# Output projection of the third attention from split weights and split contexts, last residual and store in two halves, and a new table of steps with both x loads first

## The chip, the cores and the metric

The kernel runs on 8 cores of one Trainium2 chip, each with the same program on its own two batches. The metric is the device time of the slowest core in microseconds. PE stands for TensorE, DVE for VectorE, ACT for ScalarE, POOL for GpSimd and SP for SyncE.

## The reference

Two transformer blocks in sequence, on x of 16 batches x 128 tokens x 512 features (fp32). Layer 0 is self attention, cross attention on an encoder state, and an MLP; layer 1 is cross attention on the same encoder state and an MLP. There are 16 heads of 32 features.

```python
ln = layernorm(x); q, k, v = split(ln @ w_qkv + b_qkv)
x = x + merge(softmax(mask(q k^T / sqrt(32))) v) @ w_ao + b_ao      # attention 1
ln = layernorm(x); q = ln @ w_q + b_q; k, v = split(ctx @ w_kv + b_kv)
x = x + merge(softmax(mask(q k^T / sqrt(32))) v) @ w_co + b_co      # attention 2
x = x + gelu(layernorm(x) @ w1 + b1) @ w2 + b2                      # first MLP, 512 -> 2048 -> 512
...                                  # layer 1: q from layernorm(x), k and v from ctx
x = x + merge(attention) @ cproj_w + cproj_b                        # attention 3
x = x + gelu(layernorm(x) @ fc_w + fc_b) @ proj_w + proj_b          # second MLP
```

## The kernel before

All work of a core is a list of named steps, `SCHEDULE` (line 59), written as a table of words. Each engine walks the same list in the same order and does the steps that concern it; semaphores join the engines. So the place of a word in the table sets the order on every engine's queue, and a step that waits holds all that its engine has behind it. A star behind a word gives part of the step to another engine (a weight difference, a normalisation, a bias add or the low part of a norm to POOL in place of DVE; a turned tile to DVE in place of ACT).

The words, with g for the attention (0, 1, 2), l for the residual, b for the batch and c or i for a chunk of 128:

- G: a load issued by SP. Gx is x of one batch, Ge the encoder state with all column vectors (560 KB), Gw a 256 KB weight chunk to be split (a ring of 10), Gh a 256 KB weight chunk used whole (a ring of 8), Gr a bias row, Gm and Gk masks.
- W: a weight chunk is rounded to fp32r by ACT (`w_hi`, line 609) and its difference made by DVE (line 736) or POOL (line 874). A product of split operands is then three fp32r matmuls, hi hi, lo hi and hi lo, against one fp32 matmul (two records in the trace) of whole operands.
- C: the encoder state is split. K, Q, V: keys, queries, values; K1 uses whole weights and the raw encoder state (line 460), the others split ones (lines 447 to 452, 467 to 469). P: queries of attentions 2 and 3 from whole weights.
- S: scores. M: mask and minimum per head (DVE). E: exponential (ACT, line 640). R: reciprocal and normalisation. T: tile turned by PE and copied out. A: context of a tile, copied to `ctx_t` by DVE (line 809). O: output projection, one fp32 product per batch and chunk from `ctx_t` and a whole weight (line 557).
- X: residual add (line 710) and statistics (DVE), with the inverse root on POOL. N: normalised rows. B: bias of the next residual. Z: the rows turned by PE, scaled and shifted by ACT and DVE and, for the norms ahead of split products, split on DVE or POOL.
- H, J: hidden chunk of an MLP, GELU on ACT, split on DVE (lines 842, 844) into a ring of 8. J does it per batch from whole weights. F: one chunk's share of the second product (split).

PSUM has four banks for scores and hidden chunks and four for everything else, given out in table order. Before the table PE does 14 matmuls on an identity. After it SP stores the two batches as their last residual is done.

Around the change the table of before runs, on PE: K1.3 K1.0 Z0.1 K1.2 Z0.0 K1.1, then the eight steps of K0 and Q0, S0.0 and the values. In the third attention, after P2.0, the end on PE is T2.7 O2.1.0 A2.6 A2.7 O2.1.1 Z4.0 O2.1.2 O2.1.3 J1.0.0 J1.1.0 J1.2.0 F1.0.0 F1.1.0 F1.2.0 Z4.1 J1.3.0, and on DVE X4.1 J1.0.0 WH1.8 J1.1.0 J1.2.0 N4.1 Z4.1.

Of the kernel before, what the change touches and what calls it, by code (L numbers as in the profile page):

```python
# [48 lines left out]
def steps_of(table):  # L49
# [15 lines left out]
    T0.0 Gw24 Gw25 R0.1 T0.1 R0.2* M0.4 Gh13 R0.3* Gh14 Gh15 V0.1.3 A0.0 M0.5 A0.1 M0.6 E0.4 R0.4* T0.2 T0.3 A0.2
    A0.3 E0.5 M0.7 R0.5* Gw26 WV2.0 E0.6 R0.6* E0.7 O0.0.0 O0.0.1 O0.0.2 O0.0.3 X1.0 Gr4 V1.0.2 V1.0.3 T0.4 N1.0
    WV2.2 T0.5 WK2.1* Gw27 A0.4 Z1.0 A0.5 R0.7 T0.6* P1.0 B1.0 T0.7 S1.0 M1.0 E1.0 A0.6 A0.7 M1.1 M1.2 E1.1 E1.2
    Gr5 O0.1.0 O0.1.1 Gh16 R1.0* O0.1.2 O0.1.3 X1.1 R1.1 N1.1 V1.1.0 V1.1.1 V1.1.2 T1.0 M1.3 K2.1 A1.0 WK2.3* Z1.1
    WK2.2 E1.3 R1.2* V1.1.3 B1.1 WH0.1 T1.1 WK2.0 R1.3* P1.1 A1.1 WH0.0 T1.2 WV2.1 Gr6 S1.1 M1.4 T1.3 A1.2 E1.4
    K2.2 Gr7 M1.5 M1.6 A1.3 V2.0.0 M1.7 E1.5 D2 Gw28 Gw29 R1.4* R1.5* O1.0.0 O1.0.1 O1.0.2 O1.0.3 X2.0 E1.6 WH0.7  # L70
    WV2.3 E1.7 R1.6 R1.7* K2.3 N2.0 WH0.2* Gw30 Gw31 Gh17 Gh18 Gh19 Gh20 Gw32 Gw33 K2.0 T1.4 T1.5 WH0.4* V2.0.1
    A1.4 Gh21 Gh22 Gw34 B2.0* Gw35 A1.5 Z2.0* O1.1.0 T1.6 T1.7 WH0.6* Gw36 A1.6 O1.1.1 A1.7 Gh23 O1.1.2 O1.1.3
    X2.1 N2.1 V2.1.0 Gw37 Gw38 V2.0.2 V2.0.3 V2.1.1 Z2.1 V2.1.2 WH0.8 V2.1.3 Gw39 Gw40 WH0.3 Gw41 WF0.0* Gw42 Gw43
    Gw44 Gw45 Gw46 Gw47 WF0.1 H0.0 WH0.5 H0.1 WH0.9 H0.2 WF0.4* WF0.3* H0.3 B2.1* H0.4 H0.5 H0.6 H0.7 WF0.6 Gw48
# [922 lines left out]
```

## Time and profile before

| | us |
|---|---|
| median of 3 runs | 230.41 (229.69 to 230.85) |
| the profiled execution | 231.46 |
| its span on the slowest core (core 2) | 229.7 |
| spans of the eight cores | 225.7 to 229.7 |
| PE busy on core 2 | 211.9 (92%) |
| DVE, ACT, POOL busy | 167.9, 131.1, 80.1 |

The profile is of one execution, on the slowest core unless another is named; times run from that core's first instruction. Starts and busy times are in us. Matmuls are pipelined, so that the step from one start to the next tells what a matmul costs in a row, and the printed length also holds its latency. The name behind an arrow in brackets is what ended the engine's idle time.

### The profile page before, as it was taken

What the parts mean: (1) busy time and instruction counts of PE and PEld (TensorE: products, weight loads), DVE (VectorE), ACT (ScalarE), POOL (GpSimd) and SP (SyncE); (2) the same over time, 40 slices, a digit from 0 to 9 for tenths busy, and PEclk for the clock granted to TensorE, in tenths of its full rate; (3) what the DMA queues carried; (4) which work ended last, traced back from release to release, by engine and by line L of the source; (5) the groups of instructions that cost most, each with busy time, mean ns of one, the idle gap of its engine ahead of it and who ended that gap; (6) DMA issues with size and microseconds to landing.
All of it is one profiled execution on the core that took longest, in us unless ns stands there. A gap on an engine that the chain in (4) does not pass through costs nothing.

```text
span 229.7 us, 4734 instructions; the slowest of 8 cores (225.7 to 229.7 us)
## 1 busy us (share of the span) xinstructions
PE 211.9 (92%) x1564; PEld 174.9 (76%) x1564; DVE 167.9 (73%) x497; ACT 131.1 (57%) x385; POOL 80.1 (35%) x73
## 2 busy tenths in 40 slices
...
PEclk9959999999999999999999999999999999999999
...
GB/s 151 281 315 224 216 307 259 267 1 0 3 46 284 178 222 237 89 200 303 282 76 198 207 256 97 40 4 0 187 0 92 187 55 228 174 93 0 4 0 91
DMA packets 18312, 33.62 MB, mean 146 GB/s; under 512 B 2160, under 2 KB 2288, under 8 KB 18288
## 3 DMA queue, kind: packets, MB, share of 16 engines
...
HBM read 32.78 MB, written 0.52 MB: 145 GB/s over the span
## 4 chain that ended last, share of the span: by engine, by line
PE 62%; DVE 20%; ACT 6%; DMA 4%; issue 4%; POOL 2%; SPq 1%; DVEq 0%; ACTq 0%
PE m_bank L460 9%; PE m_bank L467 7%; PE m_bank L468 7%; PE m_bank L469 7%; PE s_bank L447 6%; PE s_bank L452 6%; PE s_bank L449 6%; DVE probs L780 5%; ACT probs L640 5%; DMA w_whole<-in_whole 4%; DVE probs L775 4%; PE s_bank L460 2%; PE m_bank L566 2%; PE m_bank L452 2%; PE m_bank L449 2%
## 5 line engine op out<-in xcount | busy, mean ns | idle before, releaser
L874 POOL TENSOR_TENSOR w_lo<-w_stage,w_hi 128x512 fp32r<-128x512 f32 x33 | 47.1, 1440 | 56.5 <-ACT w_hi L609 56.5
L609 ACT ACTIVATE w_hi<-w_stage 128x512 fp32r<-128x512 f32 x84 | 49.1, 625 | 15.0 <-PE s_bank L452 10.0
L736 DVE TENSOR_TENSOR w_lo<-w_stage,w_hi 128x512 fp32r<-128x512 f32 x51 | 41.3, 830 | 9.3 <-ACT w_hi L609 9.1
L640 ACT ACTIVATE probs<-probs,mn 128x128 f32<-128x128 f32 x96 | 37.2, 391 | 5.4 <-DVE mn L780 5.4
L882 POOL TENSOR_TENSOR probs<-probs,rsum 128x512 f32<-128x512 f32 x16 | 17.1, 1075 | 46.5 <-DVE rsum L788 46.5
L467 PE MATMUL m_bank<-w_hi,h_hi 128*128 128x512 f32 x64 | 25.3, 396 | 1.5 <-DVE h_lo L844 1.2
L676 ACT ACTIVATE probs<-s_bank,enc_cols 128x256 f32<-128x256 f32 (+1 forms) x36 | 15.6, 448 | 18.4 <-PE s_bank L452 16.8
L842 DVE CAST h_hi<-probs 128x256 fp32r<-128x256 f32 (+1 forms) x36 | 17.3, 481 | 11.0 <-ACT probs L676 10.9
L468 PE MATMUL m_bank<-w_lo,h_hi 128*128 128x512 f32 x64 | 25.0, 391 | 0.0
L469 PE MATMUL m_bank<-w_hi,h_lo 128*128 128x512 f32 x64 | 24.9, 390 | 0.0
L557 PE MATMUL m_bank<-w_whole,ctx_t 128*128 128x512 f32 x48 | 23.0, 604 | 0.0
L844 DVE TENSOR_TENSOR h_lo<-probs,h_hi 128x256 fp32r<-128x256 f32 (+1 forms) x36 | 19.3, 536 | 1.2
L664 ACT ACTIVATE src_tmp<-m_bank,enc_cols 128x128 f32<-128x128 f32 x20 | 8.0, 454 | 20.1 <-PE m_bank L566 20.1
L640 ACT ACTIVATION_READ_ACCUMULATOR probs<-probs,mn 128x1 f32 x96 | 18.2, 190 | 0.0
L447 PE MATMUL s_bank<-src_hi,w_hi 128*128 128x256 f32 x112 | 18.1, 284 | 0.0
L452 PE MATMUL s_bank<-src_lo,w_hi 128*128 128x256 f32 x112 | 18.0, 283 | 0.0
L449 PE MATMUL s_bank<-src_hi,w_lo 128*128 128x256 f32 x112 | 18.0, 283 | 0.0
L447 PEld LDWEIGHTS s_bank<-src_hi,w_hi 128*128 128x128 f32 x112 | 15.9, 191 | 1.0 <-DVE src_hi L827 0.4
L780 DVE CUSTOM_DVE_ANT_0 probs<-probs,masks_add 128x128 f32<-128x128 f32 x64 | 15.4, 296 | 0.6
L452 PEld LDWEIGHTS s_bank<-src_lo,w_hi 128*128 128x128 f32 x112 | 15.5, 192 | 0.0
L449 PEld LDWEIGHTS s_bank<-src_hi,w_lo 128*128 128x128 f32 x112 | 15.4, 192 | 0.0
L652 ACT ACTIVATE probsT<-m_bank 128x512 f32<-128x512 f32 x20 | 11.4, 593 | 6.9 <-PE m_bank L532 6.9
...
## 6 DMA issues: line engine op xcount, KB each, us to landing
w_stage<-in_weights SPq DMA_DIRECT2D x84, 256.0 KB, 4.5
w_whole<-in_whole SPq DMA_DIRECT2D x28, 256.0 KB, 6.6
rows<-in_rows SPq DMA_DIRECT2D x8, 256.0 KB, 7.9
...
x<-in_x SPq DMA_DIRECT2D x2, 256.0 KB, 6.4
out<-x SPq DMA_DIRECT2D x2, 256.0 KB, 2.0
...
```

Of the source, the lines that this page charges most:

```text
L447: nc.tensor.matmul(dst, w_hi[:, w, block(c)], hi[:, c, :], start=(c == 0), stop=False)
L449: nc.tensor.matmul(dst, w_lo[:, w, block(c)], hi[:, c, :], start=False, stop=False)
L452: last = nc.tensor.matmul(dst, w_hi[:, w, block(c)], lo[:, c, :], start=False, stop=(c == KC - 1))
L460: last = nc.tensor.matmul(dst, w_whole[:, w, block(c)], src[:, c, tokens], start=(c == 0), stop=(c == KC - 1))
L467: nc.tensor.matmul(dst, hi, w_hi[:, w, :], start=first, stop=False)
L468: nc.tensor.matmul(dst, hi, w_lo[:, w, :], start=False, stop=False)
L469: return nc.tensor.matmul(dst, lo, w_hi[:, w, :], start=False, stop=final)
L609: nc.scalar.activation(w_hi[:, n % SLOTS, :], w_stage[:, n % STAGES, :], ACT.Copy).then_inc(w_hi_done, 1)
L640: e = nc.scalar.activation(part, part, ACT.Exp, bias=mn[:, t, j:j + 1], scale=-1.0, accum_out=sums[:, t, j:j + 1])
L736: nc.vector.tensor_tensor(w_lo[:, n % SLOTS, :], w_stage[:, n % STAGES, :], w_hi[:, n % SLOTS, :].bitcast(F32), ALU.subtract).then_inc(w_l ...
L780: nc.vector.tensor_tensor_reduce(out=tile[:, batch(j)], in0=(tile if g < 2 else src)[:, batch(j)], in1=add, scale=1.0, scalar=BIG, op0=ALU ...
L874: nc.gpsimd.tensor_tensor(w_lo[:, n % SLOTS, :], w_stage[:, n % STAGES, :], w_hi[:, n % SLOTS, :].bitcast(F32), ALU.subtract).then_inc(w_l ...
```

## The change

WHOLE loses ("O", 2): the four chunks of the third attention's output projection are now loaded, rounded and split as the others (WO2.0 to WO2.3, 88 split chunks in place of 84, 24 whole ones in place of 28). The contexts of that attention are split by DVE in two operations, into the first four places of the hidden ring, and each projection step is three fp32r products. The very last residual (`LAST`, step X5.1) is added in two halves of 256 features, each stored for itself. The table is new throughout. SP's queue now begins with both x loads, the encoder and three whole weights. On PE the head is Z0.0 K1.3 K1.0 Z0.1 K1.2, then Q0 and K0, S0.0 and K1.1. M0.7 and R0.6 stand behind X1.0 and N1.0 in place of ahead of them; Z1.1, P1.1 and S1.1 stand ahead of T1.1, T1.2, A1.1 and V1.1.3. B3.0 stands ahead of X3.1, the J1.x.0 steps come together ahead of Z4.1, and N4.1 directly behind X4.1. Of the split chunks 40 have their difference on POOL (33 before), of the bias adds 6 (4), of the Z 4 (3).

```diff
-WHOLE = [("K", 1), ("O", 0), ("P", 1), ("O", 1), ("P", 2), ("O", 2), ("J", 0), ("J", 1)]
+WHOLE = [("K", 1), ("O", 0), ("P", 1), ("O", 1), ("P", 2), ("J", 0), ("J", 1)]
...
-    Gx0 Gw0 X0.0 Ge0 C0.1 D1 Gw1 Gh0 Gx1 WQ0.0 C0.2 Gh1 Gw2 Gh2 Gh3 Gw3 Gw4 Gw5 Gw6 X0.1 Gm0 Gw7 Gw8 Gr0 Gw9 C0.3
-    C0.0 N0.1 Gw10 Gw11 WK0.3 K1.3 WK0.1 Gr1 N0.0 K1.0 Gw12 Gw13 Gw14 Z0.1* K1.2 Z0.0 WK0.2 Gw15 D0 WQ0.1 Gh4 Gh5
...
-    T2.5* O2.0.2 R2.6 R2.7* WF1.1* O2.0.3 A2.4 X4.0 A2.5 T2.6 T2.7 O2.1.0 N4.0 A2.6 A2.7 Gw69 O2.1.1 Gw70 WF1.0
-    WH1.5 Z4.0* O2.1.2 O2.1.3 WH1.7 X4.1 Gw71 Gw72 J1.0.0 WH1.8 J1.1.0 J1.2.0 F1.0.0 F1.1.0 WH1.6* N4.1 F1.2.0
...
+    Gx1 Gx0 X0.1 X0.0 Ge0 N0.0 Gh0 Gh1 Gh2 D1 C0.0 Gw0 Gw1 Z0.0* K1.3 N0.1 Gw2 Gw3 Gw4 Gw5 Gw6 WK0.3 WQ0.2* K1.0
+    Z0.1 Gw7 WQ0.0 WK0.0 WK0.2 Gw8 Gw9 Gw10 Gw11 WK0.1* WV0.1 Gr0 Gr1 C0.1 K1.2 WV1.0* WQ0.1* Gw12 Gw13 Gw14 Gm0
...
+    T2.3 O2.0.1 E2.6 M2.7 E2.7 A2.2 A2.3 O2.0.2 O2.0.3 R2.5 Gw69 R2.6 T2.4 R2.7* T2.5 WF1.0* T2.6 X4.0 A2.4 A2.5
+    T2.7 A2.6 O2.1.0 O2.1.1 N4.0 WH1.6 A2.7 Z4.0* Gw70 O2.1.2 O2.1.3 X4.1 N4.1 J1.0.0 J1.1.0 J1.2.0 J1.3.0 Z4.1*
...
+LAST = SUMS[-1]
+HALVES = [slice(0, D // 2), slice(D // 2, D)]
...
+        ctx_hi, ctx_lo = h_hi[:, 0:KC, :], h_lo[:, 0:KC, :]
...
+            for n, half in enumerate(HALVES):
+                sp.wait_ge(sum_done, len(RESIDUALS) + n)
+                sp.dma_start(out[LAST[2]][:, half], x[:, LAST[2], half]).then_inc(stored, 16)
+            sp.wait_ge(stored, 16 * (NB + 1))
...
+                if ("O", g) not in WHOLE:
+                    rows_product(m_bank(("O", g, b))[:], CHUNK["O", g, c], ctx_hi[:, c, batch(b)],
+                                 ctx_lo[:, c, batch(b)], c == 0, c == KC - 1).then_inc(o_full, 1)
+                    return
...
+                if step == LAST:
+                    for half in HALVES:
+                        nc.vector.tensor_tensor(x[:, b, half], m_bank((kind, g, b))[:, half], x[:, b, half], ALU.add)\
+                            .then_inc(sum_done, 1)
+                    return
...
+                bank = m_bank(("T", g, i))
+                nc.vector.tensor_copy(ctx_hi[:, c, batch(b)], bank[:, 0:S]).then_inc(ctx_hi_done, 1)
+                dve.wait_ge(ctx_hi_done, CTX_SPLIT.index(step) + 1)
+                nc.vector.tensor_tensor(ctx_lo[:, c, batch(b)], bank[:, 0:S], ctx_hi[:, c, batch(b)].bitcast(F32),
+                                        ALU.subtract).then_inc(ctx_done, 1)
```

## Rows read from the trace of the kernel before

**Rows 1.** Spans of the cores and mean granted clock of their TensorE.

```profile
core 2: 229.7 us, clock 0.984
core 5: 225.7 us, clock 1.000
```

**Rows 2.** Page, part 2: granted clock, tenths of full speed, in 40 slices.

```profile
PEclk9959999999999999999999999999999999999999
```

**Rows 3.** Timeline of PE, core 2, head: start, length, engine, line, operation, [idle before].

```profile
12.51 6.07 PE L460 MATMUL m_bank<-enc_cols,w_whole 128*128 128x256 f32 x16 [4.94 <-DMA w_whole<-in_whole]
...
18.85 1.89 PE L460 MATMUL m_bank<-enc_cols,w_whole 128*128 128x256 f32 x8
...
21.02 1.89 PE L460 MATMUL m_bank<-enc_cols,w_whole 128*128 128x256 f32 x8
22.56 0.83 PE L447 MATMUL m_bank<-src_hi,w_hi 128*128 128x256 f32 x4
```

**Rows 4.** Timeline of PE, core 5, head.

```profile
9.88 1.97 PE L460 MATMUL m_bank<-enc_cols,w_whole 128*128 128x256 f32 x8 [3.43 <-DMA w_whole<-in_whole]
...
18.46 0.74 PE L447 MATMUL m_bank<-src_hi,w_hi 128*128 128x256 f32 x4
```

**Rows 5.** Timeline of SP's queue, core 2: fourth and fifth transfer, start and length of issue.

```profile
2.10 0.43 SPq L387 DMA_DIRECT2D w_stage<-in_weights  x1
2.57 0.43 SPq L392 DMA_DIRECT2D w_whole<-in_whole  x1
```

**Rows 6.** DMA issues: size, us to landing, issued from 2.0, 2.5 and 226 us on.

```profile
w_stage<-in_weights SPq DMA_DIRECT2D x1, 256.0 KB, 8.4
...
w_whole<-in_whole SPq DMA_DIRECT2D x1, 256.0 KB, 9.8
...
out<-x SPq DMA_DIRECT2D x1, 256.0 KB, 2.0
```

**Rows 7.** Busy us by stretch: PE, weight load, DVE, ACT, POOL; clock, DMA share, GB/s.

```profile
34.98:57.00 22.02, 20.16 (x180) 14.09 (x184) 20.97 (x98) 18.46 (x76) 8.37 (x8) 1.00 0.40 133
57.00:104.79 47.79, 46.12 (x377) 33.06 (x374) 38.27 (x139) 29.91 (x103) 17.37 (x16) 1.00 0.52 160
104.79:150.25 45.46, 45.46 (x294) 41.48 (x294) 33.23 (x56) 22.36 (x44) 18.52 (x13) 1.00 0.60 176
150.25:177.33 27.08, 24.56 (x249) 17.65 (x248) 22.71 (x109) 21.96 (x84) 8.99 (x9) 1.00 0.18 52
177.33:189.41 12.08, 10.55 (x80) 9.46 (x80) 10.44 (x24) 7.47 (x17) 3.47 (x3) 1.00 0.42 132
189.41:226.55 37.14, 37.10 (x231) 33.25 (x230) 22.63 (x44) 14.10 (x29) 14.15 (x10) 1.00 0.24 82
```

**Rows 8.** Timeline of PE, core 2, from the last two O2 steps to Z4.1.

```profile
175.61 1.88 PE L557 MATMUL m_bank<-w_whole,ctx_t 128*128 128x512 f32 x4
...
182.64 0.50 PE L467 MATMUL m_bank<-w_hi,h_hi 128*128 128x512 f32 x1 [1.17 <-DVE h_lo L844]
...
183.44 0.40 PE L467 MATMUL m_bank<-w_hi,h_hi 128*128 128x512 f32 x1
...
184.13 0.60 PE L566 MATMUL m_bank<-ident,z 128*128 128x128 f32 x4
```

**Rows 9.** Timeline of DVE, core 2: a context copy, two differences, the last residual.

```profile
163.71 0.25 DVE L809 COPY ctx_t<-m_bank 128x128 f32<-128x128 f32 x1
...
180.14 0.29 DVE L844 TENSOR_TENSOR h_lo<-probs,h_hi 128x128 fp32r<-128x128 f32 x1
...
181.21 1.38 DVE L844 TENSOR_TENSOR h_lo<-probs,h_hi 128x128 fp32r<-128x128 f32 x1
...
226.55 0.69 DVE L710 TENSOR_TENSOR x<-m_bank,x 128x512 f32<-128x512 f32 x1 [1.35 <-PE m_bank L469]
```

**Rows 10.** Timeline of POOL, core 2, beside the longer difference.

```profile
181.18 1.26 POOL L874 TENSOR_TENSOR w_lo<-w_stage,w_hi 128x512 fp32r<-128x512 f32 x1 [0.57 <-ACT w_hi L609]
```

More of the change, by code:

```diff
@@ L65 @@
[L65 to L74, printed above, removed]
@@ new lines @@
+    WF0.6 Gw53 Gw54 H0.9 H0.10 F0.3.0 F0.4.0 WF0.7 H0.11 F0.4.1 WF0.11* WH0.13 WF0.10* WF0.15 F0.5.1 F0.6.1 Gh19
+    WF0.12 WO2.3 WF0.9* F0.5.0 H0.12 Gh20 WO2.0* Gh21 H0.13 F0.6.0 Gh22 F0.7.0 WF0.8* Gw55 Gw56 H0.14 F0.7.1 H0.15
+    F0.8.0 Gw57 Gw58 Gw59 F0.9.0 WF0.14 F0.10.0 Gw60 F0.11.0 F0.12.0 Gw61 WF0.13 WH1.5 F0.13.0 Gw62 Gw63 F0.14.0
+    WO2.1 F0.15.0 X3.0 N3.0 F0.8.1 F0.9.1 F0.10.1 F0.11.1 F0.12.1 WO2.2 WH1.7* Z3.0 F0.13.1 WF1.2* B3.0 F0.14.1
+    F0.15.1 X3.1 N3.1 P2.0 WF1.1* Z3.1 S2.0 M2.0 E2.0 Gw64 M2.1 M2.2 E2.1 R2.0* M2.3 R2.1 P2.1 E2.2 E2.3 T2.0*
@@ new lines @@
+    T2.1* R2.2* S2.1 M2.4 A2.0 E2.4 B3.1* M2.5 O2.0.0 R2.3* R2.4* Gw65 M2.6 Gw66 A2.1 E2.5 Gw67 Gh23 Gw68 T2.2
+    T2.3 O2.0.1 E2.6 M2.7 E2.7 A2.2 A2.3 O2.0.2 O2.0.3 R2.5 Gw69 R2.6 T2.4 R2.7* T2.5 WF1.0* T2.6 X4.0 A2.4 A2.5
+    T2.7 A2.6 O2.1.0 O2.1.1 N4.0 WH1.6 A2.7 Z4.0* Gw70 O2.1.2 O2.1.3 X4.1 N4.1 J1.0.0 J1.1.0 J1.2.0 J1.3.0 Z4.1*
+    WH1.4 F1.0.0 WH1.12* WH1.9* F1.1.0 WF1.3 Gw71 Gw72 Gw73 J1.0.1 F1.2.0 WF1.5 J1.1.1 J1.2.1 Gw74 J1.3.1 WH1.13
+    H1.4 WF1.4* Gw75 WH1.10 WH1.8 Gw76 H1.5 F1.0.1 F1.1.1 F1.2.1 WF1.7* Gw77 B4.0* WF1.11* H1.6 H1.7 WH1.11* Gw78
@@ L89 @@
+    Gw79 F1.3.1 F1.4.1 WF1.10* F1.5.1 Gw80 H1.8 H1.9 Gw81 H1.10 WH1.15* Gw82 F1.3.0 F1.4.0 B4.1 F1.5.0 Gw83 WF1.6*
+    H1.11 WH1.14* WF1.8 WF1.12 H1.12 F1.6.0 Gw84 WF1.14 F1.7.0 H1.13 WF1.9* F1.6.1 H1.14 F1.8.0 F1.9.0 Gw85
+    F1.10.0 F1.11.0 Gw86 WF1.15* F1.7.1 F1.12.0 WF1.13 H1.15 F1.8.1 F1.9.1 F1.10.1 F1.13.0 F1.14.0 F1.15.0 X5.0
+    F1.11.1 F1.12.1 F1.13.1 F1.14.1 F1.15.1 X5.1 Gw87
 """)
@@ L158 @@
 SUMS = order("X")
+LAST = SUMS[-1]
+assert not SCHEDULE or SHARES[-1] == ("F", 1, HC - 1, LAST[2])
+HALVES = [slice(0, D // 2), slice(D // 2, D)]
 RESIDUALS = [s for s in SUMS if s[1]]
```

45 lines of the change are left out of this document (24 added, 21 removed).

## The prediction

> **What bounds the kernel now.** I read the spans of the cores first, because the time is that of the slowest. Core 2 takes 229.7 us and core 5 takes 225.7 us with the same program, 4.0 us apart [rows 1]. The PE timelines of the two say where that lies. The unbroken stream of rounded products for Q0 and K0 (first matmul of line 447) starts at 22.56 us on core 2 [rows 3] and at 18.46 us on core 5 [rows 4], 4.1 us apart. What is left to the end is 207.1 us on core 2 (229.7 - 22.56) and 207.2 us on core 5 (225.7 - 18.46). So the end of the head decides the span one for one, and the reader should look there first.
>
> In the head PE waits for a transfer: its first K1 step starts at 12.51 us on core 2 and 9.88 us on core 5, in both because the first whole weight had to land [rows 3, 4]. That weight is the fifth transfer in SP's queue, issued at 2.57 us [rows 5], and took 9.8 us to land, that is until 12.37 us [rows 6]. Then the clock: the slice from 11.5 to 17.2 us ran at 0.5 of full speed [rows 2], so 1.2 GHz, after an idle of 4.94 us; the first two K1 steps took 6.07 us on core 2, while core 5, whose clock stayed at 1.000 for the whole span, took 1.97 us for one [rows 1, 3, 4].
>
> After the head I read busy time by stretch [rows 7]. PE works 45.46 of 45.46 us in the first MLP (H0, F0) and 37.10 of 37.14 in the second: bound by PE, with nothing to win but work taken away. The first attention leaves PE idle for 1.86 us (22.02 - 20.16), the second for 1.67 (47.79 - 46.12), the third for 2.52 (27.08 - 24.56), the start of the second MLP for 1.53 (12.08 - 10.55). In the third attention DVE is busy 22.71 and ACT 21.96 of 27.08 us, so PE is not its bound.
>
> **Loads in the head.** Before, the queue is x0, weight, encoder, weight, whole weight. After, it is x1, x0, encoder, whole weight: the whole weight is fourth, and the bytes ahead of it are 256 + 256 + 560 KB, those that were ahead of the second weight. That one was issued at 2.10 us and took 8.4 us, until 10.5 us [rows 5, 6]. So K1.3 starts 1.9 us sooner on core 2 (12.37 - 10.5). Ends: 0 if its landing hangs on one late DMA engine and not on its place, 2.6 if core 2 comes to where core 5 is (12.51 - 9.88). I take 1.9. The weights that move back come 7th and later; ACT can round them only after K1.3 is evicted, and K0/Q0 need them after three K1 steps, so those steps hide them; without that cover each place in the queue costs between 0.43 us (one issue [rows 5]) and 1.9 us (the fourth landing to the fifth [rows 6]).
>
> **Order in the head.** Before, four K1 steps and two Z stand ahead of the Q0/K0 stream; after, three K1 steps, with Z0.0 put in front of them all, in time in which PE waits anyway, since both x loads land first. One K1 step with one Z takes 2.17 us (21.02 - 18.85 [rows 3]): the stream starts 2.17 us sooner. Z0.1 stays ahead of one last K1 step, which covers its eviction as before.
>
> **The clock in the head.** Core 2's two slow K1 steps cost 6.07 us against about 3.9 at core 5's clock (2 x 1.97): 2.1 us. PE's wait shrinks to some 2.6 us (from 7.57, which is 12.51 - 4.94, to 10.6, less Z0.0), so the fall may be shorter or not come; on no row can I see which. I take 0, ends 2.1 us gained and 2.1 lost (should the third step be slow as well).
>
> **K1.1 comes back.** It moves behind S0.0, 1.89 to 1.97 us of PE [rows 3, 4] in a stretch with 1.86 us of idle PE [rows 7], where DVE is busy 20.97 of 22.02 us; and M0.7 with R0.6 leaves DVE's queue ahead of X1.0. I take 0; if PE has no hole in the right place, +1.9.
>
> **Second attention.** Its work is the same, its order not: X1.1 comes one M earlier, but P1.1 and S1.1 now come before T1.1, T1.2, A1.1 and V1.1.3, so that less PE work is left to cover the norm ahead of Z1.1. I take +0.5; ends -1.7 (all idle gone) and +1.7 (idle doubled).
>
> **O2 from split weights.** Each of the 8 steps was one fp32 product, two of them 1.88 us, so 0.94 each [rows 8]; three rounded products take 0.69 (184.13 - 183.44, up to the next instruction [rows 8]). That is 8 x 0.25 = 2.0 us of PE less. Added: four chunks through ACT, DVE and POOL in the first MLP, where ACT is busy 22.36 and DVE 33.23 of 45.46 us [rows 7]: hidden by PE, 0; without cover up to 1.26 us each (a difference on POOL [rows 10]). Added too: a second operation per context, ahead of which DVE waits for its own copy. A copy takes 0.25 us and a 128x128 difference 0.29 [rows 9], so 8 x 0.3 = 2.4 us of DVE in the third attention; behind the waiting DVE stand the M2 steps, and ACT's exponentials behind these. Against it B3.0, one normalisation, one turned copy and one weight difference leave DVE there, about as much. The end of this stage is the last context, O2.1.2 and O2.1.3, then J1.0.0: two steps are 0.5 us shorter. I take -0.5; ends -2.0 and +2.4.
>
> **N4.1 ahead of J1.** Before, DVE does J1.0.0, WH1.8, J1.1.0 and J1.2.0 between X4.1 and N4.1, and one difference in there took 1.38 us instead of 0.29; PE waited 1.17 us for it and Z4.1 came only at 184.13 us [rows 8, 9]. After, N4.1 follows X4.1 directly and J1.3.0 comes ahead of Z4.1 on PE, so the 1.53 us of idle there [rows 7] go. I take -1.5; ends 0 and -1.53.
>
> **A rule weighed.** The row of 1.38 us runs beside a POOL difference from 181.18 us that lasts 1.26 us, and ends 0.15 us after it [rows 9, 10]. The Trainium skill, SBUF — State Buffer, "Who interferes with whom", says that a DVE instruction with two SBUF inputs and a GpSimd one that reads SBUF exclude each other for the whole instruction. The trace agrees, and by that rule the new context difference, which reads PSUM and one SBUF tile, is not held. The new table gives POOL 10 more operations (40 weight differences for 33, 6 bias adds for 4, 4 Z for 3); that is a rival below.
>
> **Last residual in halves.** The add took 0.69 us [rows 9]. Two halves end about 0.1 us later, and SP issues two transfers at 0.43 us each [rows 5], the second some 0.2 us later than the one before; a store takes 2.0 us to land [rows 6]. If that were bytes alone, a half would take 1.0. I take +0.2; ends -0.8 and +0.6. By the Trainium skill, DMA: Bandwidth & Descriptors, "Anatomy of one DMA", about 2.0 us is fixed (fitted there on transfers that GpSimd issues) and the rest goes by bytes; an estimate by that page puts the term near -0.1 us.
>
> **The sum.** -1.9 - 2.17 + 0 + 0 + 0.5 + 0 - 0.5 - 1.5 + 0 + 0.2 = -5.4 us. The profiled execution took 231.46 us, 1.8 us more than its span of 229.7 and 1.05 more than the median of the runs, 230.41. It would come out at 226.1; the median at 225.0.
>
> **Rivals.** (a) *The clock stays up* in the head on the slowest core too: 2.1 us more, 222.9 us. For it speaks core 5; against it that core 5 alone shows it, after an idle of 3.43 us. (b) *Only the head pays*: K1.1 is not covered (+1.9) and the two late gains (-0.5, -1.5) go into ACT's exponentials or waits for DVE: -5.4 + 1.9 + 2.0 = -1.5, 228.9 us. For it speak the full DVE and ACT of the attentions. (c) *The whole weight lands no sooner*, as the slowest DMA engine sets it: -5.4 + 1.9 = -3.5, 226.9 us. (d) *Both (b) and (c)*: +0.4, 230.8 us, no change. (e) *POOL becomes the bound*, slower: each of the 10 added POOL operations that meets a DVE difference on the path holds it for 1.09 us (1.38 - 0.29). Five use up the gain (5.4 / 1.09), from the seventh the kernel is slower by over 0.5%; all ten give 230.41 - 5.4 + 10.9 = 235.9 us. Against it: POOL is busy 8.37, 17.37 and 8.99 us in the attentions [rows 7], and the MLPs, where many of the ten lie, have DVE to spare.
>
> **How the numbers follow.** Forecast 0.55, (a) 0.15, (b) 0.14, (c) 0.07, (d) 0.05, (e) 0.04. Forecast, (a), (b) and (c) are faster by over 0.5% (below 229.26 us; 0.5% is about what a measurement of this kernel can tell from no change): 0.91, less 0.01 for the upper side of (b). The range of 222.2 to 228.6 us takes in (a), (c), the head's ends and part of (b); it leaves out (d), (e) and the upper half of (b).
>
> **What would show it.** K1.3 starts near 10.6 us and the Q0/K0 stream near 18.5 us on the slowest core, and the span is that start plus about 206 us. Z0.0 is done before K1.3. Z1.0 comes no later after S0.0 than now. In the third attention X4.0 no longer waits behind a context, N4.1 follows X4.1, and PE has no idle between O2.1.3 and H1.4. The last store lands no sooner after the last matmul. I am wrong if the fourth transfer lands after 12 us, if the Q0/K0 stream has holes waiting for weights, or if DVE differences above 1 us stand on the chain of waits in the attentions.

## The result, and the profile after

The changed kernel takes 242.14 us (median of 4 runs, 241.27 to 242.43), the kernel before beside it 230.05 us: a ratio of 1.0522, 95% interval [1.0461, 1.0584], so 5% slower where 2.3% faster was forecast. The profiled execution took 242.43 us, 1.7 us more than its span. The first view to read is again the spans of the cores.

```profile
core 0: 239.2 us, clock 0.873
core 1: 238.9 us, clock 0.873
core 2: 224.7 us, clock 1.000
core 3: 224.9 us, clock 0.992
core 4: 239.4 us, clock 0.873
core 5: 240.7 us, clock 0.868
core 6: 221.0 us, clock 1.000
core 7: 223.1 us, clock 0.992
```

Four cores took 221.0 to 224.9 us, below all eight of before [rows 1]. The other four took 238.9 to 240.7 us, and they come as neighbours: 0 with 1, 4 with 5. The page of core 5, the slowest, tells what they have in common: part 2, the granted clock, and the shares of part 4, the chain. The last line is the chain of core 2 of before.

```profile
PEclk9998888888888888888888888888869999999999
...
PE 89%; DVE 4%; DMA 3%; issue 2%; SPq 1%; ACT 0%; DVEq 0%
...
PE 62%; DVE 20%; ACT 6%; DMA 4%; issue 4%; POOL 2%; SPq 1%; DVEq 0%; ACTq 0%
```

From the fourth slice on, for some two thirds of the span, the clock stands at 8 tenths, a level that is neither of the two (1.2 and 2.4 GHz are 0.5 and 1.0 in these rows) and that no row of before shows [rows 2]. PE rises from 62% of the chain before to 89%. Busy time by stretch, on core 0 and then on core 6 (PE, weight load, DVE, ACT, POOL; clock, DMA share, GB/s):

```profile
12.00:14.00 2.00, 2.00 (x13) 1.75 (x13) 1.16 (x3) 1.60 (x4) 0.67 (x2) 1.00 1.05 316
14.00:16.00 2.00, 2.00 (x12) 1.61 (x11) 1.69 (x4) 2.00 (x6) 0.80 (x1) 0.88 1.04 325
16.00:18.00 2.00, 2.00 (x17) 2.00 (x17) 2.00 (x3) 1.91 (x6) 1.34 (x1) 0.81 1.02 352
...
175.00:176.00 1.00, 0.60 (x3) 0.54 (x3) 0.95 (x6) 1.00 (x6) 0.70 (x1) 0.85 0.00 0
...
16.00:18.00 2.00, 2.00 (x19) 2.00 (x18) 1.97 (x4) 2.00 (x5) 1.34 (x1) 1.00 0.96 315
```

The clock goes to 0.81 between 14 and 16 us and back to 1.0 between 175 and 176 us. In the clock record of the trace the four cores go to 0.8125 at 14.5 to 15.0 us, the two of a pair some 0.2 us apart (each counted from its own first instruction), and leave it at 175.6 to 177.1 us; core 5 then runs at 0.5 for another 3.4 us. Single executions of the kernel before show the level too, and every one of the changed kernel does; so the ratios below are made from executions without it, except those of the unchanged new kernel, while the medians are of all executions.

The same view by stage, for before (core 2), after at full clock (core 6) and after at 0.81 (core 0). The stages are: from the first rounded product of Q0/K0 to Z2.1, to Z3.0, to Z3.1, to Z4.0, to the end of the last matmul.

```profile
22.56:102.74 80.18, 76.08 (x640) 57.29 (x639) 67.63 (x241) 55.84 (x192) 31.75 (x28) 1.00 0.51 165
102.74:147.72 44.98, 44.98 (x289) 40.83 (x290) 34.26 (x58) 23.13 (x45) 18.52 (x13) 1.00 0.66 191
147.72:153.82 6.10, 6.10 (x47) 5.70 (x47) 3.00 (x7) 1.95 (x5) 0.81 (x2) 1.00 0.02 4
153.82:175.18 21.36, 18.84 (x211) 12.92 (x210) 18.39 (x99) 19.10 (x77) 8.18 (x8) 1.00 0.19 58
175.18:226.51 51.33, 49.80 (x317) 43.87 (x315) 35.11 (x71) 23.28 (x49) 17.62 (x13) 1.00 0.29 93
```

```profile
14.74:94.88 80.14, 76.75 (x647) 58.43 (x647) 66.73 (x239) 57.95 (x197) 37.98 (x33) 1.00 0.59 180
94.88:140.76 45.88, 45.24 (x290) 40.86 (x291) 39.41 (x66) 26.19 (x51) 16.76 (x12) 1.00 0.73 224
140.76:146.85 6.09, 6.09 (x46) 5.69 (x46) 4.21 (x9) 2.67 (x7) 3.67 (x4) 1.00 0.45 133
146.85:168.57 21.72, 18.78 (x216) 13.92 (x215) 18.98 (x103) 19.30 (x77) 9.09 (x9) 1.00 0.06 22
168.57:217.97 49.40, 49.13 (x322) 44.18 (x318) 37.21 (x66) 22.75 (x47) 21.46 (x16) 1.00 0.25 77
...
15.13:105.93 90.80, 88.12 (x647) 67.83 (x647) 67.88 (x238) 58.07 (x197) 37.42 (x33) 0.81 0.55 157
105.93:157.33 51.40, 50.95 (x290) 46.41 (x290) 39.97 (x66) 26.32 (x51) 16.54 (x12) 0.81 0.72 200
157.33:164.48 7.15, 7.15 (x46) 6.74 (x45) 3.60 (x8) 2.59 (x7) 3.85 (x4) 0.81 0.41 112
164.48:186.70 22.22, 19.81 (x216) 15.21 (x214) 19.01 (x103) 19.51 (x77) 8.76 (x9) 0.90 0.06 14
186.70:236.10 49.40, 49.13 (x322) 44.19 (x318) 37.23 (x66) 22.76 (x47) 21.48 (x16) 1.00 0.31 80
```

Two comparisons stand in these rows. Core 0 against core 6, the same program in the same execution: 0.81 costs 10.66 us in the first two attentions, 5.52 in the first MLP, 1.06 and 0.50 behind it, 17.7 us in all, and nothing once the clock is back. Core 6 against before: at full clock the new stages take 203.23 us where the old ones took 203.95, and they begin at 14.74 us where core 2 of before began at 22.56 and its best core at 18.46 [rows 3, 4]. PE's timeline of the head shows why, on core 6 and then on core 0:

```profile
8.78 3.69 PE L472 MATMUL m_bank<-enc_cols,w_whole 128*128 128x256 f32 x16 [0.85 <-DMA w_whole<-in_whole]
12.31 0.60 PE L582 MATMUL m_bank<-ident,z 128*128 128x128 f32 x4
12.74 1.89 PE L472 MATMUL m_bank<-enc_cols,w_whole 128*128 128x256 f32 x8
14.74 0.74 PE L459 MATMUL m_bank<-src_hi,w_hi 128*128 128x256 f32 x4
15.32 0.64 PE L461 MATMUL m_bank<-src_hi,w_lo 128*128 128x256 f32 x4
15.80 0.64 PE L464 MATMUL m_bank<-src_lo,w_hi 128*128 128x256 f32 x4
...
15.79 0.70 PE L461 MATMUL m_bank<-src_hi,w_lo 128*128 128x256 f32 x4
16.32 0.70 PE L464 MATMUL m_bank<-src_lo,w_hi 128*128 128x256 f32 x4
```

K1.3 starts at 8.78 us (8.78 to 9.91 on the eight cores) behind a wait of 0.85 us, where before it waited 4.94 or 3.43 [rows 3, 4]. Two K1 steps take 3.69 us at full clock and took 6.07. Four products of 256 columns take 0.48 us from start to start at full clock (15.80 - 15.32) and 0.53 at 0.81 (16.32 - 15.79).

Core 6 is the best core, however. On core 2, also at full clock, the stream starts only at 18.30 us, and on core 3 at 18.44. ACT and PE of core 2:

```profile
15.33 1.29 ACT L625 ACTIVATE w_hi<-w_stage 128x512 fp32r<-128x512 f32 x2 [3.43 <-DMA w_stage<-in_weights]
...
18.30 0.74 PE L459 MATMUL m_bank<-src_hi,w_hi 128*128 128x256 f32 x4 [1.91 <-DVE src_hi L855]
```

ACT waits 3.43 us for a split weight to land, and the turned tiles of Z0.1 stand behind this rounding in its queue, so PE waits for them at the start of the stream. On core 6 ACT's waits for weights ahead of Z0.1 come to 0.50 us.

### The profile page after: what moved, and what is told of

Same layout as the page of the kernel before. It is cut to its first block, busy times and chain, and to the rows that moved or that the text cites. A ratio compares the mean times of both kernels' runs of the same rounds, so it can differ in the third digit from the quotient of the medians.

```text
span 240.7 us, 4772 instructions; the slowest of 8 cores (221.0 to 240.7 us)
## 1 busy us (share of the span) xinstructions
PE 228.0 (95%) x1572; PEld 191.6 (80%) x1572; DVE 174.4 (72%) x499; ACT 135.3 (56%) x390; POOL 92.9 (39%) x83
## 4 chain that ended last, share of the span: by engine, by line
PE 89%; DVE 4%; DMA 3%; issue 2%; SPq 1%; ACT 0%; DVEq 0%
PE m_bank L472 11%; PE m_bank L479 10%; PE m_bank L481 9%; PE m_bank L480 9%; PE m_bank L573 7%; PE s_bank L464 6%; PE s_bank L461 6%; PE s_bank L459 6%; PE m_bank L544 5%; PE s_bank L533 3%; PE m_bank L557 3%; DMA w_whole<-in_whole 3%; PE s_bank L472 3%; PE m_bank L459 3%; PE m_bank L464 3%; PE m_bank L461 3%
## 5 line engine op out<-in xcount | busy, mean ns | idle before, releaser
L902 POOL TENSOR_TENSOR w_lo<-w_stage,w_hi 128x512 fp32r<-128x512 f32 x40 | 56.1, 1414 | 47.3 <-ACT w_hi L625 47.1
L625 ACT ACTIVATE w_hi<-w_stage 128x512 fp32r<-128x512 f32 x88 | 50.9, 623 | 14.5 <-PE s_bank L464 7.6
L757 DVE TENSOR_TENSOR w_lo<-w_stage,w_hi 128x512 fp32r<-128x512 f32 x48 | 44.3, 949 | 4.5 <-ACT w_hi L625 4.4
L479 PE MATMUL m_bank<-w_hi,h_hi 128*128 128x512 f32 x72 | 30.6, 425 | 1.8 <-issue 1.2
L480 PE MATMUL m_bank<-w_lo,h_hi 128*128 128x512 f32 x72 | 29.8, 413 | 0.0
L481 PE MATMUL m_bank<-w_hi,h_lo 128*128 128x512 f32 x72 | 29.7, 413 | 0.0
L870 DVE CAST h_hi<-probs 128x256 fp32r<-128x256 f32 (+1 forms) x36 | 16.3, 454 | 11.6 <-ACT probs L692 11.6
L472 PE MATMUL m_bank<-src_tmp,w_whole 128*128 128x128 f32 x128 | 18.0, 310 | 0.5 <-DVE src_tmp L848 0.5
L479 PEld LDWEIGHTS m_bank<-w_hi,h_hi 128*128 128x128 f32 x72 | 14.6, 202 | 5.0 <-issue 2.1
L472 PEld LDWEIGHTS m_bank<-src_tmp,w_whole 128*128 128x128 f32 x128 | 17.5, 223 | 1.1 <-ACT src_tmp L680 0.8
L573 PE MATMUL m_bank<-w_whole,ctx_t 128*128 128x512 f32 x32 | 18.3, 714 | 0.0
L668 ACT ACTIVATE probsT<-m_bank 128x512 f32<-128x512 f32 x21 | 11.9, 597 | 10.5 <-PE m_bank L544 10.3
L481 PEld LDWEIGHTS m_bank<-w_hi,h_lo 128*128 128x128 f32 x72 | 14.6, 203 | 3.2
```

Of the source, the lines that this page charges most:

```text
L472: last = nc.tensor.matmul(dst, w_whole[:, w, block(c)], src[:, c, tokens], start=(c == 0), stop=(c == KC - 1))
L479: nc.tensor.matmul(dst, hi, w_hi[:, w, :], start=first, stop=False)
L480: nc.tensor.matmul(dst, hi, w_lo[:, w, :], start=False, stop=False)
L481: return nc.tensor.matmul(dst, lo, w_hi[:, w, :], start=False, stop=final)
L573: nc.tensor.matmul(m_bank(("O", g, b))[:], ctx_t[:, c, batch(b)], w_whole[:, w, :], start=(c == 0), stop=(c == KC - 1)).then_inc(o_full, 1)
L625: nc.scalar.activation(w_hi[:, n % SLOTS, :], w_stage[:, n % STAGES, :], ACT.Copy).then_inc(w_hi_done, 1)
```

## Experiments

The question is what sets 0.81 off; a second one is what each term of the sum was worth. The expectations number the theories as they came up. Theory 1 is that neither core of a pair loses its clock in the head, 1b the same behind an idle, 2 that something else in the new table sets it off, whatever the clock did in the head, 3 that both cores begin K1.3 early at full clock, 4 that it belongs to one chip, 5 that it takes a pause between warm-up and K1.3 with the clock kept up.

The level is counted by pairs: a pair of neighbouring cores (0 and 1, and so on) in one execution counts where the mean clock of both is below 0.96.

| steps, loads | warm-up matmuls | pairs at 0.81 |
|---|---|---|
| before | 14 | 5 of 300 |
| new (result, e5) | 14 | 28 of 44 |
| new (e7) | 20 | 8 of 12 |
| new (e4; e8 with whole O2) | 28 | 0 of 8; 6 of 28 |
| new (e13) | 36 | 2 of 24 |
| new (e15, e18; e17) | 5 | 0 of 24, 2 of 24; 3 of 24 |
| new (e1; e11, e12) | 0 | 0 of 16; 3 of 24, 6 of 24 |
| new steps, old loads (e3) | 14 | 0 of 8 |
| old steps, new loads (e9) | 14 | 3 of 28 |
| new, split weights held back (e10; e14 filled) | 14 | 3 of 48; 7 of 52 |
| new, K1.3 late (e16) | 20 | 1 of 24 |
| old (e6; e2) | 24; 36 | 3 of 36; 0 of 32 |

**Once more (e5).** The kernel as it is.

> The new kernel unchanged, timed against the kernel before in five rounds. Theory 1b (0.81 comes where both cores of a neighbouring pair, 0 with 1, 2 with 3, 4 with 5, 6 with 7, keep full clock through an idle of PE ahead of K1.3 and then start K1.3 together): most executions have at least one such pair and take 239 to 243 us, and in each execution the pairs at 0.81 are those of which neither core's clock fell. Theory 4 (0.81 was a state of the chip on which the new kernel was first timed): no core shows it here and the time is 222 to 226 us.

241.87 us over 7 executions, ratio 1.0518 [1.0499, 1.0538], and in the profiled one all eight cores at 0.871 to 0.873 with spans of 238.4 to 239.8 us. All 11 executions of the new kernel had at least one such pair. Theory 1b comes close here: of the 16 pairs without the level, 15 have a core with a mean clock of 0.983 to 0.992, as after a fall to 0.5, and in one both cores kept 1.0. Theory 4 falls as well: pairs at the level came up on each of the four chips that the runs met.

**The warm-up taken away or made longer (e1, e4, e13).**

```diff
-WARM = 14
+WARM = 0        # e1; 28 in e4, 36 in e13
```

> The new kernel with the 14 matmuls on the identity left out, so that PE comes cold into its first K1 step. Theory 1 (the granted clock of 0.81 comes where both cores of a neighbouring pair went from the warm-up into the Q0/K0 stream without a fall of the clock): no core shows 0.81, K1.3 and K1.0 take some 5 to 6 us at half clock, the Q0/K0 stream starts near 17 us on all cores and the time is 224 to 228 us. Theory 2 (0.81 comes from something else in the new table, whatever the clock did in the head): four to six cores show 0.81 again and the time is 240 us or more.

226.39 us, ratio 0.9885 [0.9832, 0.9938]; spans 222.2 to 224.3 us, no pair at 0.81. One number in the head turns 5% slower into 1% faster. K1.3 starts as early (8.9 to 10.3 us), but runs at half clock until 11.4 to 14.0 us.

> The new kernel with 28 in place of 14 matmuls on the identity: PE is busy from the warm-up until K1.3, no core's clock falls in the head. Theory 1: all eight cores show 0.81, time 240 to 243 us. If 0.81 were a matter of chance or of the chip's place, half the cores would show it, as in the new kernel.

225.1 us in two executions, ratio 0.9808 [0.9754, 0.9862]; no pair. PE has no pause ahead of K1.3 on five of the eight cores and waits 0.51 to 1.07 us on three, and K1.3 starts at 9.86 to 11.56 us.

> The new kernel with 36 warm-up matmuls, so that PE has no pause before K1.3, which then starts at 11.3 to 12 us, late and at full clock on every core. Theory 5 (0.81 needs a pause after the warm-up in which the clock stays up on both cores) and theory 3 (it needs an early K1.3) both expect at most 2 of 28 pairs at 0.81. Time without it: stream near 17 to 17.6 us, span 223.5 to 224, so 225.3 to 225.8 us. If a third of the pairs or more are at 0.81, both fall.

227.08 us, ratio 0.9882 [0.9854, 0.991]; 2 of 24 pairs, both in one execution. The warm-up now ends at 11.6 to 12.8 us and itself delays K1.3, to 11.85 to 13.04 us, more than I had written.

**A warm-up just short of K1.3 (e7).** WARM = 20.

> The new kernel with 20 matmuls on the identity: the warm-up ends near 8.3 us, Z0.0 follows, and K1.3 starts at 9 to 10 us after an idle of well under 1 us, at full clock on all cores. Theory 3: 0.81 on most pairs, as K1.3 starts before 9.8 us, 239 us or more. Theory 1b: 0.81 on few pairs or none, since the idle is nearly gone, 222 to 226 us.

241.78 us, 8 of 12 pairs. On the four cores that went to 0.81 in the profiled execution PE waited at most 0.69 us ahead of K1.3, and on core 3 the view shows no wait between Z0.0 and K1.3, so a long idle isn't the cause. In this execution the pairs at 0.81 had both K1.3 at 8.76 to 9.50 us; in the two others one core began at 10.11 or 10.14.

**The old kernel with a warmer head (e2, e6).** WARM = 36 and 24 in the kernel before.

> The kernel before with 36 in place of 14 matmuls on the identity, so that PE is busy until the first whole weight lands near 12 us and its clock does not fall. Theory 1: both cores of pairs show 0.81 from some 20 us on, and the time is 240 to 245 us, with the old table and the old projection. Theory 2, or theory 3 (0.81 comes where the Q0/K0 stream starts before about 15.5 us, since this one starts at 18 us or later): no core shows 0.81 and the time is 226 to 229 us, as core 5 had it in the profile of the kernel before.

229.77 us, ratio 1.0008 [0.9988, 1.0028], no pair of 32, though in the profiled execution no core's clock fell in the head. Theory 1 falls as it was put.

> The kernel before with 24 matmuls on the identity: the warm-up ends near 9.5 us, then PE idles 1 to 3 us until K1.3 at 10 to 12.5 us, and the clock should fall on few cores. Theory 1b: pairs show 0.81 and executions take 240 us or more, with the old table. Theory 3 (0.81 comes where K1.3 starts before some 9.8 us, or the Q0/K0 stream before 15.5 us): no core shows 0.81, 226 to 229 us.

229.88 us, ratio 0.9984 [0.9963, 1.0006], 3 of 36 pairs, while in 20 pairs both cores kept full clock through the head without it. So 1b is no rule either.

**Loads and order apart (e3, e9).** e3 takes the old head of SP's queue into the new table, e9 the new one into the old table.

```diff
-    Gx1 Gx0 X0.1 X0.0 Ge0 N0.0 Gh0 Gh1 Gh2 D1 C0.0 Gw0 Gw1 Z0.0* K1.3 N0.1 Gw2 Gw3 Gw4 Gw5 Gw6 WK0.3 WQ0.2* K1.0
+    Gx0 Gw0 Ge0 Gw1 Gh0 Gx1 X0.1 X0.0 N0.0 Gh1 Gw2 Gh2 D1 C0.0 Z0.0* K1.3 N0.1 Gw3 Gw4 Gw5 Gw6 WK0.3 WQ0.2* K1.0
```

```diff
-    Gx0 Gw0 X0.0 Ge0 C0.1 D1 Gw1 Gh0 Gx1 WQ0.0 C0.2 Gh1 Gw2 Gh2 Gh3 Gw3 ...
+    Gx1 Gx0 X0.0 Ge0 C0.1 D1 Gh0 Gh1 Gh2 Gw0 Gw1 WQ0.0 C0.2 Gw2 Gh3 Gw3 ...
```

> The new kernel with the first nine loads of SP's queue in nearly the old order (x0, weight, encoder, weight, whole weight, x1, whole weight, weight, whole weight) and Z0.0, K1.3 as in the new table. K1.3 starts 10 to 12.5 us, after a longer idle of PE, so that the clock falls on most cores. Theories 1 and 3: 0.81 on none or on one pair, time 224 to 228 us where it is on none. Theory 2: 0.81 on four to six cores, over 240 us.

> The kernel before with one edit: SP's first words in the new order (x1, x0, encoder, three whole weights, then the split chunks); the order of all other steps is the old one. K1.3 should start near 9 us instead of 10 to 12.5. Theory 3 (the third level of 0.81 comes where both cores of a pair begin K1.3 early at full clock, whatever else the program does): at least a third of the pairs of cores show a mean granted clock near 0.87, and the time is some 243 to 246 us. Rival (the level comes from something else in the new table, such as the Z0.0 ahead of K1.3, three K1 steps in place of four, or the other engines' work in the head): no pair, and the loads alone are worth 1 to 2 us, so 228 to 229 us against 229.8.

Each half alone is slower than before: 232.25 us, ratio 1.012 [1.006, 1.0179], and 232.69 us, ratio 1.0105 [1.0066, 1.0143]. PE's timeline in the head, of e3 and then of e9, both core 0:

```profile
14.40 1.12 PE L582 MATMUL m_bank<-ident,z 128*128 128x128 f32 x4 [7.46 <-DVE z L741]
15.31 5.65 PE L472 MATMUL m_bank<-enc_cols,w_whole 128*128 128x256 f32 x16
```

```profile
9.75 5.38 PE L460 MATMUL m_bank<-enc_cols,w_whole 128*128 128x256 f32 x16 [1.91 <-DMA w_whole<-in_whole]
16.87 0.66 PE L566 MATMUL m_bank<-ident,z 128*128 128x128 f32 x4 [1.73 <-DVE z L720]
```

With the old loads Z0.0, in front of K1.3, waits 7.46 us, since the new table has DVE take x1 first, and x1 is the sixth transfer again; with the old steps K1.3 is early (9.06 to 10.41 us), but Z0.1 holds PE for want of z. In both profiled executions the clock falls to 0.5 in the head, in e3 on all eight cores and in e9 on seven. 0.81 came on 0 of 8 and 3 of 28 pairs: neither half of the change has it as the whole does.

**Transfers held back, PE broken or not (e10, e14), and K1.3 late behind a pause (e16).**

```diff
                 if step[0] == "G":
+                    if step[1:] == ("w", 0):
+                        sp.wait_ge(c_full, nth(COLUMNS, ("K", 1, 3)))
                     loads[step[1]](step[2])
...                                                        # e14 has this too, on PE
+                    if step == ("K", 1, 2):
+                        for _ in range(FILL):              # FILL = 14
+                            nc.tensor.matmul(s_banks[S_BANKS - 1][:, 0:S], ident[:], ident[:], start=True, stop=True)
```

> The new kernel, but SP waits for the end of K1.3 before it issues the first split chunk, so that K1.3 starts as early as before (9 to 9.9 us, full clock) and the DMA queues are nearly quiet from the landing of the third whole weight to about 13 us. The stream of Q0 and K0 then waits for weights and starts about 4 us later, near 19 to 20 us. If the early K1 steps alone set the level of 0.81: it comes as in the new kernel, on a third or more of the pairs, and the time is 244 to 247 us. If it takes the heavy transfers beside the first matmuls, or matmuls without a pause from K1.3 on: no pair, and about 229 to 230 us.

> As e10 (SP holds the split chunks back until K1.3 is done, so transfers pause from about 10 to 12 us), with 14 identity matmuls, some 2.8 us, behind K1.2 so that PE does not stop between K1.2 and the stream. If transfers beside the first K1 steps are what sets 0.81 off: at most 4 of 28 pairs, as in e10, and about 230 us. If it is an unbroken PE after the pause: most of the pairs whose clock does not fall, so over 10 of 28, and 244 to 247 us.

230.66 and 230.54 us, ratios 1.0025 [1.0, 1.005] and 1.0019 [0.9994, 1.0045]: what the head gained goes into waits for weights. The stretches of core 2, of e10 and then of e14:

```profile
10.00:12.00 2.00, 2.00 (x11) 1.77 (x10) 1.33 (x4) 0.34 (x2) 0.95 (x1) 1.00 0.03 10
16.00:18.00 2.00, 0.12 (x1) 0.12 (x2) 1.12 (x4) 1.26 (x4) 1.27 (x1) 1.00 0.87 243
```

```profile
10.00:12.00 2.00, 2.00 (x11) 1.74 (x11) 1.15 (x3) 0.47 (x1) 1.12 (x1) 1.00 0.02 7
16.00:18.00 2.00, 2.00 (x20) 2.00 (x19) 0.09 (x2) 1.79 (x5) 1.09 (x1) 1.00 0.81 264
```

K1.3 was as early (8.79 to 10.12 us in e10) and at full clock, but transfers ran at 0 to 18 GB/s from 10 to 12 us in place of 242 to 370 on the cores of the new kernel. The level fell from 28 of 44 pairs to 3 of 48 with PE idle behind K1.2, and stayed rare, 7 of 52, with PE busy throughout. An early K1.3 is not enough by itself, nor an unbroken PE. The edit changes more than the transfers, though: the stream starts at 16.5 to 20.4 us, so that a late stream is not told apart from quiet queues.

```diff
+                    if c == 3:                             # e16, K1.3 on PE, WARM = 20
+                        pe.wait_ge(whole_loaded[2], 16)
```

> The new kernel with 20 warm-up matmuls, and K1.3 waits for the third whole weight, so that there is again a pause of 1.5 to 3 us behind the warm-up, but K1.3 starts only at 10.5 to 11.5 us. Theory 5 (pause, then both cores at full clock): 0.81 on most pairs whose clock did not fall, over 10 of 28, onset about 5 us behind K1.3, near 16 us; 243 to 244 us. Theory 3 (an early K1.3): at most 3 of 28, and 225.5 to 226 us.

227.34 us, ratio 0.9891 [0.9859, 0.9924], K1.3 at 10.08 to 12.02 us, 1 of 24 pairs. In 6 of the others both cores kept full clock through the pause. Theory 5 asked for over 10 of 28, and most of the pairs whose clock did not fall; only 7 pairs kept their clock, and 1 of them went to 0.81. So theory 5 falls, though on few pairs, and the early start remains part of it.

**A short warm-up (e15, e18).** WARM = 5, twice, on two chips.

> The new kernel with 5 warm-up matmuls in place of 14: the pause before K1.3 grows from some 2 us to 4 or 5, so that the clock falls, or never rises, on nearly every core and K1.3 and K1.0 run partly at half clock. Theory 5: at most 2 of 28 pairs at 0.81; stream at 16.5 to 18.5 us, span up to 225, time 226 to 226.8 us. Theory 3 in its loose form (the early start alone, at whatever clock): a third of the pairs or more, 242 us.

> e15 once more, on the chip of e17. If a pause long enough for the clock to fall keeps 0.81 away: 0 to 1 of 24 to 28 pairs, 226.3 to 227.4 us. If e15 was chance, a tenth of the pairs or more.

226.95 us, ratio 0.988 [0.9853, 0.9907], without a pair; then 227.39 us, ratio 0.987 [0.9826, 0.9915], with 2 of 24. So a cold start of K1.3 makes the level rare but doesn't rule it out.

**The prices of the terms (e8, e11, e12, e17).** All against the new kernel at full clock. e8 takes O2 back to whole weights and one copy per context (in its table the WO2 words go, and five whole loads come in for four split ones), e11 puts N4.1 behind three J, e12 makes the last residual and store one piece.

```diff
-WHOLE = [("K", 1), ("O", 0), ("P", 1), ("O", 1), ("P", 2), ("J", 0), ("J", 1)]        # e8, WARM = 28
+WHOLE = [("K", 1), ("O", 0), ("P", 1), ("O", 1), ("P", 2), ("O", 2), ("J", 0), ("J", 1)]
...
-X4.1 N4.1 J1.0.0 J1.1.0 J1.2.0 J1.3.0 Z4.1*                                           # e11, WARM = 0
+X4.1 J1.0.0 J1.1.0 J1.2.0 N4.1 J1.3.0 Z4.1*
...
-HALVES = [slice(0, D // 2), slice(D // 2, D)]                                         # e12, WARM = 0
+HALVES = [slice(0, D)]
```

> The new kernel with 28 matmuls on the identity (no 0.81 in e4) and with the third attention's projection from whole weights and one context copy, as before, the other steps in the order of the new table. Against e4 (225.1 us) the split projection alone is undone. By the prediction's step the split gives 0.5 us (ends -2.0 and +2.4), so this takes 225.6 us. The rival that DVE's second operation per context costs more than PE gains has it below 225 us; that the split brings the 2.0 us of PE has it near 227 us.

Four of its seven executions had pairs at 0.81 (median 243.19 us); the other three give a ratio of 0.9846 [0.9829, 0.9863]. From the start of the stream to the end the kernel takes 207.5 to 207.7 us, e4 206.3 to 206.7: some 1.2 us more. But the stages part it: from Z3.1 to the last matmul, where O2 lies, e8 takes 71.4 us and the new kernel 71.12 (6.09 is the stage ahead of Z3.1; 21.72 + 49.40). The split is worth 0.3 us; the other 0.8 lies in the first MLP (46.7 us against 45.88), and DVE and POOL of e8, core 0, show where:

```profile
141.43 1.50 DVE L741 TENSOR_SCALAR z<-x,stats,rstd 128x512 f32<-128x512 f32 x1 [0.66 <-POOL rstd L921]
...
141.37 1.28 POOL L902 TENSOR_TENSOR w_lo<-w_stage,w_hi 128x512 fp32r<-128x512 f32 x1
```

The normalisation ahead of Z3.0 takes 1.50 us beside a POOL difference; in the new kernel, with no POOL operation there, it takes 0.55.

> The new kernel without warm-up matmuls (226.4 us in its own run), and N4.1 again behind J1.0.0, J1.1.0 and J1.2.0 on DVE, with J1.3.0 behind it. By the step of the prediction the direct place of N4.1 is worth 1.5 us, so 227.9 us. Rival: with J1.3.0 and Z4.1 on POOL in the new table the place itself is worth little (0 to 0.3 us), so 226.4 to 226.7. No core at 0.81 in either.

226.86 us, ratio 0.9871 [0.9837, 0.9906]; from Z3.1 to the last matmul 71.4 us against 71.12. The place of N4.1 is worth 0.3 us, not 1.5.

> The new kernel without warm-up matmuls (226.4 us), with the last residual and its store in one piece as before. By the prediction the halves cost 0.2 us (ends: 0.8 saved, 0.6 lost), so 226.2 us. Rival: the time to land goes by bytes and a half lands about 0.2 us sooner than a whole, which pays for the second issue: 226.4 to 226.6. The last rows of the timeline decide: from the last matmul to the end of the last store.

Four of its six executions had pairs at 0.81, so its median of 242.0 us says nothing on the store; the other two took 226.27 and 227.11 us. From the last matmul to the end the trace gives 3.16 to 3.23 us on the eight cores, median 3.18; with halves, in e1, 3.08 to 3.21, median 3.12. A half lands in 1.8 us and the whole in 2.0 [rows 6]. The halves save less than 0.1 us.

The first MLP is 0.90 us longer than before (45.88 against 44.98). Its start on core 6 of the new kernel, on PE, DVE and POOL:

```profile
98.74 0.48 PE L464 MATMUL s_bank<-src_lo,w_hi 128*128 128x256 f32 x2 [0.64 <-DVE src_lo L858]
...
96.86 1.73 DVE L858 TENSOR_TENSOR src_lo<-src_tmp,src_hi 128x512 fp32r<-128x512 f32 x1
...
96.75 1.29 POOL L902 TENSOR_TENSOR w_lo<-w_stage,w_hi 128x512 fp32r<-128x512 f32 x1 [0.79 <-ACT w_hi L625]
```

H0.0 waits for the low part of Z2.1, which takes 1.73 us on DVE beside WH0.4 on POOL. e17 gives WH0.4 to DVE.

```diff
-... Gh17 Gw43 Z2.1 Gw44 B2.1 WH0.4* V2.0.2 ...            # WARM = 5
+... Gh17 Gw43 Z2.1 Gw44 B2.1 WH0.4 V2.0.2 ...
```

> The new kernel with 5 warm-up matmuls (as e15), and the difference of the weight WH0.4 done by DVE, where it stands behind Z2.1, in place of POOL. If the POOL operation holds the DVE difference of Z2.1: that difference falls from 1.73 to about 0.7 us, the idle of 0.64 us ahead of the first hidden chunk's third product goes, the first MLP is some 0.6 to 0.9 us shorter, and the time is 226.1 to 226.3 us. If the length comes from something else: 1.7 us stays, and 227 us. At most 2 of 28 pairs at 0.81.

DVE and PE at the same place, core 0 of e17:

```profile
99.31 0.69 DVE L858 TENSOR_TENSOR src_lo<-src_tmp,src_hi 128x512 fp32r<-128x512 f32 x1
...
100.38 0.64 PE L464 MATMUL s_bank<-src_lo,w_hi 128*128 128x256 f32 x4
```

1.73 us become 0.69, PE's wait is gone, the first MLP is back at 45.0 us, and the stream to the end takes 205.6 to 205.8 us, on the new kernel's cores at full clock 206.3 to 206.5. The median is 226.05 us, ratio 0.9818 [0.9782, 0.9854], as good as e4's two executions (0.9808), and it has the shortest way from the stream to the end. But 2 of its 6 executions, at 241.5 and 241.7 us, had pairs at it (3 of 24 pairs), and the kernel before 5 of 300; who must live with the worst execution gains nothing yet.

## Why the prediction was wrong

**The clock in the head** is the step that failed. It was put at 0 with ends of 2.1 us gained and 2.1 lost, and it weighed only a fall to 0.5 in the head. At 0.5 things went better than forecast: 2 of 8 cores fell to it in the profiled execution, 7 of 8 before. But the two pairs in which both cores kept their clock, and began K1.3 at 9.0 to 9.7 us with weights still landing, went to 0.81, and this took 17.7 us on core 0. Cores 2 and 6 began as early; their neighbours, 3 and 7, had fallen to 0.5. Rival (a), that the clock stays up, came true in the head and led to the opposite of its price. No row of before could price the level, since none shows it; but a range made from the head's own few us could not hold a change of clock that lasts for the 160 us behind it.

Without it the total comes near the sum. The forecast for the profiled execution was 226.1 us; its slowest core at full clock, core 3 with 224.9 us, would have given 226.6 with the 1.7 us around the span. Against the kernel before, e1 gained 1.2% and e4 1.9%, where 2.3% was forecast. Part of the agreement is luck, since errors of the terms cancel: the stream starts at 18.44 us on core 3 (forecast 18.5), and from there to the end it is 206.5 us against 207.1, so 0.6 us gained where the terms behind the head add up to 1.3. By term:

- **Loads in the head**, -1.9: K1.3 starts at 9.91 us on the latest core and not 12.51, -2.6, the end of the range that core 5 set. Forecast: near 10.6.
- **Order in the head**, -2.17: from K1.3 to the stream 5.96 us on core 6 (14.74 - 8.78) against 8.58 on core 5 of before, -2.6. But on core 2, at full clock like these two, it is 8.88 us (18.30 - 9.42), and nothing is gained: the split weights that moved back in SP's queue were put at 0, as hidden by the K1 steps, and there one of them held ACT for 3.43 us. The start near 18.5 us came true by an earlier K1.3 and a longer way from it. The two terms were also added as if they were independent; e3 and e9 show that either alone loses over 1%, as PE then waits for z.
- **K1.1 comes back**, 0, and **Second attention**, +0.5: from the stream to Z2.1 80.14 us against 80.18, so together 0.0, and PE's idle there fell from 4.10 us to 3.39. That fits a K1.1 that falls into holes of PE, as argued; the two were not tried apart.
- **O2 from split weights**, -0.5: by e8 it saves 0.3 us. Its 2.0 us less of PE was too large. The 1.88 us of two old steps [rows 8] hold the latency of the last; the next instruction starts 1.72 us after the first, so a step took 0.86 us and not 0.94:

```profile
177.33 2.84 PE L460 MATMUL s_bank<-src_tmp,w_whole 128*128 128x128 f32 x24
```

- **N4.1 ahead of J1**, -1.5: from Z4.0 to the last matmul PE's idle fell from 1.53 us (51.33 - 49.80) to 0.27, so -1.26 and the step's size was right. Its reason was half right: e11 gives the place of N4.1 only 0.3 us. The rest may be J1.3.0, which e11 leaves ahead of Z4.1; that was not tried by itself.
- **Last residual in halves**, +0.2: less than 0.1 us saved by e12; a half lands in 1.8 us, not in half the time of a whole. The estimate near -0.1 us that stood beside the term was the nearer one.
- The first MLP was put at 0 and cost 0.9. This is **rival (e)**, not as ten holds but as one: a POOL weight difference beside the one DVE difference for which PE waits. e17 shows it. By the rule that the prediction weighed (the Trainium skill, SBUF — State Buffer, "Who interferes with whom") a DVE operation with two SBUF inputs contends with a POOL operation that reads SBUF; the trace agrees a second time: 1.73 us against 0.69, begun 0.11 us after POOL's 1.29 us and ended 0.55 us after it. The same section says that a tensor_scalar can be held too; e8 agrees, 1.50 us against 0.55.

What the prediction named as signs came out for the head (the span is the stream's start plus 206.3 us on core 6, forecast about 206), for Z0.0 ahead of K1.3 and, but for 0.27 us, for PE between O2.1.3 and H1.4. One did not: the last store lands slightly sooner after the last matmul, not later. The sign that was missing was to look at the granted clock of the stages behind the head, and at neighbours.

**What stays open** is what the chip reacts to. What the runs show: in the traced executions every core at 0.81 (16 cores, in the result, e5 and e7) began K1.3 before 10 us at full clock, as did its neighbour, and the level began 4.4 to 5.5 us later. The level came on 36 of 56 pairs of the new kernel with 14 or 20 warm-up matmuls, and on 44 of 724 pairs of all other kernels. Taking away any one of the early start (e16), the transfers beside it (e10, e14), the warm-up (e1, e15, e18), or making the warm-up run into K1.3 (e4, e8, e13) made it rarer: 0 to 25% of the pairs in each of these runs and in e11, e12 and e17, against 64%. None of these groups of runs was free of it. Whether all of them act through one quantity, nothing here measures. Every run drove all eight cores with data of one kind: whether a core meets the level with its neighbour idle, with fewer cores at work or with other data was not tried, so that a limit shared by cores is an open rival.
